# The memory lookup of the last cross attention: one block of batches in place of five phases

**Profiler page.** One profiled execution on the slowest core, in us unless ns is written; L12 is line 12 of the kernel. 1 busy time (PEld: TensorE's weight loads), 2 busy tenths in 40 slices (PEclk: granted clock), 3 DMA queues, 4 the chain that ended last, 5 costly groups with the idle time before them and its releaser, 6 DMA issues. The chain is left out here.

```text
span 1558.8 us, 21320 instructions
## 1 busy us (share of the span) xinstructions
PE 1232.2 (79%) x7082; PEld 625.0 (40%) x7090; DVE 971.2 (62%) x1980; ACT 885.7 (57%) x1831; POOL 557.8 (36%) x681
## 2 busy tenths in 40 slices
PE   8999677266666578977758998968968988979886
PEld 3575342022222234532214554434453434724552
DVE  3674445999999927631758635455538568628742
ACT  3684254699999936874124873144725746624643
POOL 1462024588888844100224114012102124504430
PEclk9999996599999989998879998987989999999998
DMA  4000000000000015111005300025015110000000
GB/s 151 2 2 1 29 9 1 0 0 1 0 1 0 0 75 139 26 35 41 0 1 193 57 2 18 0 64 111 1 57 138 27 57 1 2 0 1 1 1 13
DMA packets 44110, 49.03 MB, mean 31 GB/s; under 512 B 3809, under 2 KB 40801, under 8 KB 42721
## 3 DMA queue, kind: packets, MB, share of 16 engines
q1 hardware_dynamic: 40688, 46.10, 10.3%
q10 hardware_dynamic: 3312, 1.57, 0.3%
HBM read 34.55 MB, written 13.11 MB: 31 GB/s over the span
## 5 line engine op out<-in xcount | busy, mean ns | idle before, releaser
L1597 POOL TENSOR_TENSOR L_attn_z<-L_attn_state,L_attn_r 128x1024 f32<-128x1024 f32 x64 | 150.9, 2359 | 22.0 <-DVE L_attn_state L1583 14.8
L1583 DVE TENSOR_TENSOR_SCAN L_attn_state<-bank,L_attn_w 128x512 f32<-128x512 f32 x128 | 149.0, 1205 | 0.0
L1494 PE MATMUL bank<-L_attn_z,const 128*128 128x512 f32 x256 | 139.0, 672 | 0.3 <-POOL L_attn_z L1601 0.2
L953 DVE CUSTOM_DVE_ANT_0 L_xattn_core_logits<-bank,L_xattn_mask 128x256 f32<-128x256 f32 x256 | 98.6, 422 | 41.1 <-PE bank L722 28.8
L1478 PE MATMUL bank<-L_attn_rows,L_attn_select 128*128 128x512 bf16 x90 | 34.4, 439 | 83.5 <-ACT L_attn_C L1546 46.4
L1534 ACT ACTIVATE L_attn_r<-L_attn_after_dt,L_attn_half_guard,L_attn_A 128x512 f32<-128x512 f32 x128 | 96.5, 801 | 0.0
L1524 ACT ACTIVATE bank<-L_attn_dt,L_attn_A 128x510 f32<-128x510 f32 x128 | 86.4, 675 | 12.9 <-DVE L_attn_state L1583 12.9
L865 ACT ACTIVATE L_xattn_core_probs<-bank 128x512 f32<-128x512 f32 x132 | 71.6, 597 | 29.7 <-PE bank L765 21.1
L1601 POOL TENSOR_TENSOR L_attn_z<-L_attn_z,L_attn_C 128x1024 f32<-128x1024 f32 x32 | 75.8, 2368 | 23.1 <-ACT L_attn_C L1546 23.0
L1564 DVE TENSOR_TENSOR L_attn_w<-bank,L_attn_udt 128x1024 f32<-128x1024 f32 x64 | 78.2, 1222 | 5.0 <-remote 0.9
L1494 PEld LDWEIGHTS bank<-L_attn_z,const 128*128 128x128 f32 x256 | 54.7, 214 | 49.6 <-issue 40.3
(11 more groups left out here) (519 smaller groups left out, 3113.6 us busy)
## 6 DMA issues: line engine op xcount, KB each, us to landing
L_xattn_core_rows<-L_xattn_core_slots SPq DMA_DIRECT2D x48, 96.0 KB, 2.3
L_xattn_core_rows<-L_xattn_core_slots SPq DMA_DIRECT2D x12, 384.0 KB, 5.6
weights<-in_pack_L_ffn SPq DMA_DIRECT2D x2, 2118.5 KB, 8.6
L_xattn_core_slots<-L_xattn_core_k_parts SPq DMA_DIRECT2D x24, 128.0 KB, 2.1
weights<-in_pack_L_ffn SPq DMA_DIRECT2D x1, 2824.0 KB, 12.5
L_xattn_core_slots<-L_xattn_core_q_parts SPq DMA_DIRECT2D x9, 192.0 KB, 2.2
weights<-in_pack_L_xattn SPq DMA_DIRECT2D x1, 1539.5 KB, 6.2
weights<-in_pack_L_attn SPq DMA_DIRECT2D x2, 768.0 KB, 9.7
```

Of the source, the lines that this page charges most:

```text
L953: last = nc.vector.tensor_tensor_reduce(logits[:, c], scores_bank[side][:, c * S:(c + 1) * S], mask[:, 2 * b + c, :], 1.0, MASKED, ALU.add ...
L1494: last = nc.tensor.matmul(y_bank[2 * c + half][:], ident, z[:, g % NS, c], start=False, stop=False, skip_group_check=True)
L1583: nc.vector.tensor_tensor_scan(state[:, g % NS, c, ::step], a_bank[c][:, ::step], w[:, g % 2, c, ::step], 0.0, ALU.mult, ALU.add).then_inc ...
L1597: nc.gpsimd.tensor_tensor(z[:, g % NS], state[:, g % NS], r[:, g % NS], ALU.mult).then_inc(z_done, 1)
```

**Old kernel.**

| | before |
|---|---|
| median of the runs | 1564.04 us |
| the profiled execution's own time | 1560.62 us |
| its span in the profile | 1558.8 us |
| PE (TensorE matmul) busy | 1232.2 us (79%) |
| DVE (VectorE) busy | 971.2 us (62%) |
| ACT (ScalarE) busy | 885.7 us (57%) |
| POOL (GpSimd) busy | 557.8 us (36%) |
| mean granted TensorE clock | 0.913 |

**Reference program.**

```python
qp = jnp.einsum('bld,ed->ble', q, Wq)
scores = jnp.einsum('bld,bmd->blm', qp, kv)        # kv is the context
idx = jnp.argmax(scores, axis=-1)
mem = jnp.take_along_axis(kv, idx[..., None], axis=1)
mkv = jnp.einsum('bld,ed->ble', mem, Wkv)
mk, mv = jnp.split(mkv, 2, axis=-1)                 # keys 128 wide, values 8 wide
# then attention of 16 heads of depth 8 over mk and mv, and the product with Wc
```

**Patch.** The five blocks become one, with a program for each engine. The scores of one batch (two chunks) go into one bank and VectorE reads them there, so the tile `scores` and its eight copies are gone. The maximum, its place and the matrix of ones are made batch by batch, and TensorE turns a batch's matrix and gathers its keys and values as they come. The matrix of one batch is turned into the bank that held its scores. The query copies stand between batches 1 and 2 on VectorE. All four `pickT` copies move to ScalarE, and the products for keys and values of the context are spread behind the scores.

```diff
-            stream(K, "L3_xattn_project", jobs, on_sync=K.fetch_next, on_pool=lambda pool: centre_wc(pool, W("wc")))
-            stream(K, "L3_xattn_scores", [
...
-            with ExitStack() as inner:
...
-                    for c in range(2 * B):
-                        last = nc.vector.max(top[:, c, :], scores[:, c])
-                    chain.link(last)
...
-            stream(K, "L3_xattn_turn", [
...
-            stream(K, "L3_xattn_gather", [
...
+            scores_bank, probe_bank, q_bank, kv_bank = K.bank[0:4], K.bank[4:6], K.bank[6:8], (K.bank[4], K.bank[5], K.bank[7])
+            keys_bank, values_bank = K.bank[4:6], K.bank[6]
+            block = prep.enter_context(nc.Block())
...
+            @block.tensor
+            def _(pe):
...
+                def scores(b):
+                    pe.wait_ge(probe_taken, b // 2 + 1)
...
+                def turn(b):
+                    pe.wait_ge(picked, b + 1)
...
+                def keys(h):
+                    pe.wait_ge(kv_taken, h + 2)
+                    for bb in range(2):
+                        b = 2 * h + bb
+                        pe.wait_ge(turn_taken, b + 1)
...
+                for h in range(2):
+                    nc.tensor.matmul(probe_bank[h][:], W("wq"), halves(x)[h], start=True, stop=True).then_inc(probe_done, 1)
+                scores(0)
+                scores(1)
+                for h in range(2):
+                    nc.tensor.matmul(q_bank[h][:], W("wq_by_depth"), halves(x)[h], start=True, stop=True
+                                     ).then_inc(q_done, 1)
+                scores(2)
+                scores(3)
+                kv_product(0)
+                kv_product(1)
+                turn(0)
+                turn(1)
+                keys(0)
+                kv_product(2)
+                values(0)
+                turn(2)
+                turn(3)
+                keys(1)
+                values(1)
...
+            @block.vector
+            def _(dve):
+                chain = Chain(dve, own)
+
+                def pick_keys(b):
+                    cs = slice(2 * b, 2 * b + 2)
+                    dve.wait_ge(scores_done, b + 1)
+                    for c in (2 * b, 2 * b + 1):
+                        last = nc.vector.max(top[:, c, :], scores_bank[b][:, c % 2 * S:(c % 2 + 1) * S])
                     chain.link(last)
+                    for c in (2 * b, 2 * b + 1):
+                        last = nc.vector.max_index(place[:, c, :], top[:, c, :], scores_bank[b][:, c % 2 * S:(c % 2 + 1) * S])
                     chain.link(last)
+                    chain.link(nc.vector.tensor_copy(placef[:, cs], place[:, cs, 0]))
+                    nc.vector.tensor_tensor(pick[:, cs], W("position").unsqueeze(1).to_broadcast([P, 2, S]),
+                                            placef[:, cs].unsqueeze(2).to_broadcast([P, 2, S]), ALU.is_equal
+                                            ).then_inc(picked, 1)
+
+                pick_keys(0)
+                pick_keys(1)
+                for h in range(2):
+                    dve.wait_ge(q_done, h + 1)
+                    nc.vector.tensor_scalar(q[:, 0, h * HALF:(h + 1) * HALF], q_bank[h][:], 0.0, 1 / math.sqrt(DH8),
+                                            ALU.add, ALU.mult).then_inc(q_taken, 1)
+                pick_keys(2)
+                pick_keys(3)
+                dve.wait_ge(values_done, 2)
```

More of the change, by code:

```diff
@@ L2261, in L3_xattn @@
             top, place, placef = sbp("top", [P, 2 * B, 8]), sbp("place", [P, 2 * B, 8], U32), sbp("placef", [P, 2 * B])
-            scores = sbp("scores", [P, 2 * B, S])
             pick, pickT = sbp("pick", [P, 2 * B, S]), sbp("pickT", [P, 2 * B, S])
[L2264 to L2268, removed]
@@ L2269, in L3_xattn @@
-            jobs += head_jobs(K, lambda g, h: [(W("wq_by_depth"), halves(x)[h])], None, q, 1 / math.sqrt(DH8))
-            stream(K, "L3_xattn_project", jobs, on_sync=K.fetch_next, on_pool=lambda pool: centre_wc(pool, W("wc")))
-            stream(K, "L3_xattn_scores", [
-                (("act", "dve")[c % 2], P, [(0, S, [(probe[:, c * P:(c + 1) * P], ctx[:, c // 2 * S:(c // 2 + 1) * S])])],
-                 lambda bank, c=c: (nc.scalar.copy if c % 2 == 0 else nc.vector.tensor_copy)(scores[:, c], bank[:, 0:S]))
-                for c in range(2 * B)])
@@ L2275, in L3_xattn @@
-            with ExitStack() as inner:
[L2276 to L2281, removed]
-                    for c in range(2 * B):
-                        last = nc.vector.max(top[:, c, :], scores[:, c])
+            sem = Sems(nc, prep, "L3_xattn_memory")
+            probe_done, q_done, scores_done, kv_done = (sem(n) for n in ("probe_done", "q_done", "scores_done", "kv_done"))
@@ new lines, in L3_xattn @@
+            probe_taken, q_taken, kv_taken = (sem(n) for n in ("probe_taken", "q_taken", "kv_taken"))
+            own, picked, turned, turn_taken = (sem(n) for n in ("dve_own", "picked", "turned", "turn_taken"))
+            keys_done, values_done = sem("keys_done"), sem("values_done")
+            kv_chunks = ((0, 1, 2), (3, 4, 5), (6, 7))
+            scores_bank, probe_bank, q_bank, kv_bank = K.bank[0:4], K.bank[4:6], K.bank[6:8], (K.bank[4], K.bank[5], K.bank[7])
+            keys_bank, values_bank = K.bank[4:6], K.bank[6]
@@ new lines, in L3_xattn, with _, kv_product, values @@
+            block = prep.enter_context(nc.Block())
+            @block.sync
+            def _(sp):
+                K.fetch_next(sp)
+            @block.gpsimd
+            def _(pool):
+                centre_wc(pool, W("wc"))
+            @block.tensor
+            def _(pe):
+                def kv_product(i):
+                    if i < 2:
+                        pe.wait_ge(probe_taken, i + 1)
+                    else:
+                        pe.wait_ge(q_taken, 2)
+                    for n, c in enumerate(kv_chunks[i]):
+                        last = nc.tensor.matmul(kv_bank[i][:, n * KV:(n + 1) * KV], ctx[:, c * P:(c + 1) * P], W("wkv"),
+                                                start=True, stop=True)
+                    last.then_inc(kv_done, 1)
+                def scores(b):
+                    pe.wait_ge(probe_taken, b // 2 + 1)
+                    for c in (2 * b, 2 * b + 1):
+                        last = nc.tensor.matmul(scores_bank[b][:, c % 2 * S:(c % 2 + 1) * S], probe[:, c * P:(c + 1) * P],
+                                                ctx[:, b * S:(b + 1) * S], start=True, stop=True)
+                    last.then_inc(scores_done, 1)
+                def turn(b):
+                    pe.wait_ge(picked, b + 1)
+                    for mc in range(2):
+                        for lc in range(2):
+                            at = mc * S + lc * P
+                            last = nc.tensor.matmul(scores_bank[b][:, at:at + P], pick[:, 2 * b + lc, mc * P:(mc + 1) * P],
+                                                    ident, start=True, stop=True)
+                    last.then_inc(turned, 1)
+                def keys(h):
[3 more added lines that the diff above has]
+                        pe.wait_ge(turn_taken, b + 1)
+                        for mc in range(2):
+                            last = nc.tensor.matmul(keys_bank[h][:, bb * S:(bb + 1) * S], kv[:, 2 * b + mc, 0:P],
+                                                    pickT[:, 2 * b + mc, :], start=(mc == 0), stop=(mc == 1))
+                    last.then_inc(keys_done, 1)
+                def values(h):
+                    for c in range(4 * h, 4 * h + 4):
+                        for mc in range(2):
+                            last = nc.tensor.matmul(values_bank[:, c * DH8:(c + 1) * DH8],
+                                                    pickT[:, c // 2 * 2 + mc, c % 2 * P:(c % 2 + 1) * P],
+                                                    kv[:, c // 2 * 2 + mc, P:KV], start=(mc == 0), stop=(mc == 1))
+                    last.then_inc(values_done, 1)
+                for h in range(2):
[18 more added lines that the diff above has]
+                values(1)
@@ new lines, in _, with take_kv, take_turn, take_keys @@
+            @block.scalar
+            def _(act):
+                def take_kv(i):
+                    cs = kv_chunks[i]
+                    act.wait_ge(kv_done, i + 1)
+                    nc.scalar.activation(kv[:, cs[0]:cs[-1] + 1, :], kv_bank[i][:, 0:len(cs) * KV].rearrange(
+                        "p (c d) -> p c d", d=KV), ACT.Copy).then_inc(kv_taken, 1)
+                def take_turn(b):
+                    act.wait_ge(turned, b + 1)
+                    nc.scalar.activation(pickT[:, 2 * b:2 * b + 2, :], scores_bank[b][:].rearrange("p (c s) -> p c s", c=2),
+                                         ACT.Copy).then_inc(turn_taken, 1)
+                def take_keys(h):
+                    act.wait_ge(keys_done, h + 1)
+                    nc.scalar.activation(k[:, 0, h * HALF:(h + 1) * HALF], keys_bank[h][:], ACT.Copy)
+                for h in range(2):
```

(28 more changed lines are left out.)

**Outcome.** New time over old: 0.9883, so faster.

The kernel with the change took 1544.13 us (median of 4 runs, 1540.87 to 1544.45) against 1561.39 us before (4 runs, 1557.89 to 1566.14): a ratio of 0.9883, 95% interval 0.9849 to 0.9917. The medians are 17.3 us apart.

What follows compares the result with a forecast made beforehand. VectorE's chain was taken to bound the lookup: last pick near 1148.7 us plus some 7 us ends it near 1156 us, 14 us earlier. Taken off 1564.0 us, that gave 1550 us, range 1544 to 1556.5 us.

Steps and rivals of the forecast that it cites:

- The direction: Whole kernel: chance 0.88 of faster by over 0.5%, 0.10 of within 0.5%, 0.02 of slower by over 0.5%.
- Where VectorE's chain ends: Lookup: first scores 3.1 us after the start, four batches 9.8 us, query copies 1.5 us; last pick ready near 1148.7 us.
- The tail: Lookup behind the last pick: one batch's turn, its copy, key products, half the value products, value copy; some 7 us with waits.
- Which chain sets the end: Lookup: VectorE's chain of scores, picks and query copies sets the end, near 1156 us, 14 us earlier.
- The borders: Lookup: the change removes four block boundaries of about a microsecond each, along with eight copies.
- The clock: Lookup's 32 transposes: 6.74 us at granted clock 0.60, so one batch's turn was put at 1.7 us.
- The way to the other side: Lookup and attention behind: slower PSUM maximum and index, and lost clock, outweigh overlap; about 1570 us; slower by over 0.5%: 0.02.
- from the lookup to the kernel's time: Stages after the lookup follow in a chain, so its gain reaches the end: 14 us of 1564.0.

Runs made afterwards that it cites:

- the second timing: The full change, unchanged, timed once more beside the kernel before in five rounds: ratio 0.9917 (0.9897 to 0.9937), 1546.21 us against 1560.96 us.

**Why the prediction was right or wrong.**

The main cause of the measured gain is that TensorE and VectorE work at the same time where they took turns before. The lookup went from 36.09 to 21.08 us, and the edits split these 15.0 us (each time is from one trace; a turn is the transpose of a matrix of ones and zeros, which marks the picks, and a gather takes the keys and values by it):

| step | lookup, us | given back, us |
|---|---|---|
| before | 36.09 | |
| one block, no copies of the scores, phases in the old order | 31.85 | 4.2 |
| also scores first, and picks batch by batch | 28.44 | 3.4 |
| also TensorE's clock held up to the turns, by products that nobody reads | 26.48 | 2.0 |
| turns and gathers of the first two batches beside the picks: the full change | 21.08 | 5.4 |

Overlap and the clock that TensorE keeps by it are 10.8 us of the 15.0 us, the borders and the copies 4.2 us. The share of the clock depends on the order of the steps: held up in the kernel before, it gave back 2.9 us.

**The direction.** The prediction said faster, with a chance of 0.88. It was: both timings have an interval wholly below 1.

**Where VectorE's chain ends.** The prediction counted 3.1 us to the first scores, four batches of 2.45 us and 1.5 us of query copies, and so a last matrix 14.4 us after the start. Measured: 2.95 us to the first maximum and the end of the last matrix at 14.37 us. The total was right, with a little luck in its parts: a batch took 2.54 us and not 2.45 us, and the two query copies delayed the next maximum by 1.20 us and not 1.5 us.

**The tail.** It counted the turn of one batch (1.7 us, at the low clock's rate), its copy, the key products of one batch (0.9 us), half the value products and the value copy, "with waits some 7 us". Measured: 6.7 us. The sum was nearly right, but two of its terms were wrong in opposite senses. The tail held the turns of two batches, not of one, and the key products of two, not of one: the matrix of the third batch was ready at 1143.06 us, but TensorE was busy with earlier gathers until 1145.45 us. On the other side the clock had not fallen, so that two batches turned in 2.03 us, 1.0 us each and not 1.7 us. That the two errors nearly cancelled was luck.

**Which chain sets the end.** The prediction said VectorE's. With the change TensorE was busy without a gap from the start of the lookup for 19.81 us, and the value copy of 1.23 us stood behind that. The last matrix was ready at 1145.59 us, but TensorE had begun the third batch's turn only at 1145.47 us and took about 1 us for it. So the last matrix waited for TensorE, by about 0.9 us: the two chains were nearly equally long, and the prediction had added up only one of them.

**The borders.** It gave four borders "about a microsecond each". Leaving out the borders and the copies, with the phases in the old order, gave back 4.2 us in all, of which 0.8 us was faster turns. The size fits, but the run does not part borders from copies, and the sum did not use this term; it went by the chain.

**The clock.** The prediction saw that TensorE's clock stood at 0.60 during the turns, and took that rate over into the new order. Products that nobody reads, put beside VectorE's picks in the old kernel, brought the turns from 6.74 to 3.81 us. With the change the clock was at 1.00 in the whole lookup.

**The way to the other side.** It named slower maxima and indices on PSUM, and clock lost in the lookup and in the attention behind it. Neither came with the change. A maximum over 256 elements took 409 ns from SBUF and 418 ns from PSUM, a place 419 and 422 ns (medians). The stretch from the lookup to the next feed-forward took 84.08 us before and 84.21 us after, at a granted clock of 0.96 in both. That clock can be lost there is seen in one execution, in which all turns stood behind the last pick and five products that nobody reads filled TensorE's wait: the same stretch took 88.34 us at 0.87. The Trainium skill ("VectorE: DVE Perf Modes", "The TRN2 errata — SBUF-src ops pay a fixed extra latency per instruction") gives VectorE 58 cycles of fixed cost from SBUF and 120 from PSUM, at 0.96 GHz; by that an instruction on PSUM would take some 65 ns more, an estimate. The measured difference is 3 to 9 ns, and the measurement decides.

**The step that failed: from the lookup to the kernel's time.** The prediction said "the gain should reach the end" and took "14 us of 1564.0". With that it put at nothing what all other stages differ by between two kernels, and took the median of three runs, which lay 8 us apart (1557.89 to 1566.14 us), as a firm base. Measured: of the 5.9 us between the predicted 1550 us and 1544.13 us, 2.7 us are the base (1561.39 us with one more run, not 1564.04 us) and 3.2 us the gain, 17.3 us between the medians and not 14.0 us. Of these 3.2 us, 1.0 us is the lookup's, which gave 15.0 us; the prediction's own terms add up to 14.7 us and were rounded down twice, to 1156 us and to 14 us. The remaining 2.2 us lie where no instruction was changed. In the profiled pair such stages were 4.8 us shorter: 4.2 us in the self attention, where TensorE waited 2.1 us for a DMA and not 6.0 us, and 1.8 us in the last feed-forward, less 1.1 us lost earlier and 0.1 us in the attention behind the lookup. The excess did not come again in the second timing, whose medians are 14.8 us apart and whose ratio, 0.9917, is 13.0 us of 1561 us. So the saving in the lookup was sized nearly right, and the total was missed by scatter that the sum had no term for. The measured time lies at the lower edge of the range, 1544 us; 6 us below the centre was too little for a base that scatters by 8 us. Whether the change has any part in the shorter stages stays open.

**What to carry to other kernels.**

Where one engine works alone on a list of independent pieces and the next engine takes the whole list, add up both engines' work from the trace: the time after pipelining is the longer chain plus the last piece's tail. Then go through the in-order program of each engine, because the tail holds all that is queued before the last piece (here two batches, not one). And price work behind a wait at the clock that it will have in the new order: 32 small products took 5.8 to 6.7 us where TensorE had idled 4.4 to 9.6 us ahead of them, and 3.8 to 4.0 us where it had not. A gain of 1% in a kernel of this length is best read in the changed stretch: it took 21.08 and 21.07 us in two executions of the same kernel, while stages that are the same scattered by 3 to 4.6 us each. Even there look at the granted clock first: the unchanged first part of the old lookup took 6.57 us at 1.00 and 8.25 us at 0.79.

**What the runs showed of the hardware that was not expected.**

- Leaving out four block borders and eight copies gave 4.2 us of the 15.0 us. In the kernel before, TensorE's first product of a block began 1.05 us behind its last of the block before it, in two of the borders; 0.7 us of that was the last copy on VectorE, which the border waits for, and VectorE's first instruction behind a border began 0.32 us after its last.
- In the turns (128x128, float32) one weight load took 192 ns at a granted clock of 1.00 and 333 ns in the kernels in which TensorE had idled before them, at 0.60 to 0.63 (medians).
- Eight products of 128x512 beside VectorE's picks left the picks as they were: 8.43 us busy with them and 8.43 us without.
- The self attention ahead of the change, with the same instructions, took 109.9 to 110.1 us in three traces, 113.4 to 114.2 us in three others, and 111.7 us in one. TensorE's wait for a DMA was 6.0 and 2.1 us in two of them. With the turns held back behind the last pick it was 1.9 us and the stage took 114.15 us all the same, since the granted clock was 0.84 and not 0.88 and TensorE was busy for 98.3 us and not 93.9 us. What sets the wait and the clock from one execution to the next was left open.
